# GpSimd's absolutes as minimum then maximum, sums ahead of values, and latent attention's order written out by tile form

## The chip, the cores and the metric

The kernel runs on the 8 cores of one Trainium2 chip. Each core computes 128 of the 1024 rows of the output by itself (4 sequences of 256 positions, half a sequence per core); nothing is exchanged between cores, and each loads all the weights. The metric is the device time in microseconds of the slowest core. Engine names are those of the profile: PE is TensorE, DVE VectorE, ACT ScalarE, POOL GpSimd, SPq the queue from which nearly all DMAs are issued.

## What is computed

Two gated blocks, each a cross-attention and a feed-forward. This is the reference, cut:

```python
x = x + tanh(g_xattn[0]) * L0_xattn(layernorm(x), ctx, ctx)     # 16 heads, 4 groups, rope, causal
x = x + tanh(g_ffn[0])   * L0_ffn(layernorm(x))                 # ternary weights: scale = 1/mean(|w|)
x = x + tanh(g_xattn[1]) * L1_xattn(layernorm(x), ctx)          # latent attention, 16 heads
x = x + tanh(g_ffn[1])   * L1_ffn(layernorm(x))                 # 64 experts, top 8, and a shared one

# _weight_quant of L0_ffn
scale = 1.0 / clip(mean(abs(w)), EPS, None)
wq = clip(round(w * scale), -1, 1) / scale

# L1_xattn, per head h
q_big  = rope(hidden @ Wq.T @ w_kc_q)        # 192 wide
q_r    = q_big @ W_qr;  k_r = rope(kv) @ W_kr
attn   = softmax(q_r @ k_r.T)
ctx    = attn @ rope(kv) @ w_kc_kv           # then @ Wo.T
```

The mean of |w| is taken over each of the two 1024 x 256 weights, `w1` and `w2`. Scores in L1 need only the product W_qr W_kr per head, and the output only w_kc_kv Wo: these products are "folds", 16 of them, made on TensorE from weights alone (`FOLD_KINDS`: keys with an even number, output with an odd one).

## The kernel before, in words

There is one program per core, with the order of each engine written out and semaphores between the engines. An engine runs its list strictly in order: an instruction that waits holds everything behind it.

**First attention.** Four sets of four heads. Per set: `scores` (L975), `maxima` on DVE (L1377), `exps` on ACT (L715), `turn_probs` on PE (L986), evacuation by DVE (L1384) and ACT (L722), and then sums and values on PE (`sums_or_values`, L1002; part 0 is the sums, part 1 the values). DVE inverts the sums and multiplies (`normalise_sets`, L1391 and L1393), PE projects (`wout`, L1049), DVE adds to x (L1423).

**The means of |w|.** They are shared by ACT (`absolutes`, L732, most columns) and POOL (`half_absolutes`, L557 to L559, 512 columns at a time, as max(w, 0) - w/2, that is |w|/2; `fold_half`, L563, halves the width). DVE sums what POOL leaves (`sum_absolutes`, L1403), PE adds over partitions (`weight_sum`, L1028), DVE makes the scale (`weight_scale`, L1408). In DVE's list `sum_absolutes(0)` stands ahead of the first reciprocal and of the last evacuation of the fourth set; `sum_absolutes(1)` stands after the rounding of the activations (L1440). POOL then rounds the weights (L584, L591), ACT takes their signs (L749), and PE multiplies (L1068, L1092).

**Latent attention.** Eight pairs of heads p. Their stages on PE are `heads` (L1129), `queries` (L1146 for two full tiles, L1149 for four tiles of 32 columns), `reduced` (L1167 for tiles of 64 columns, L1169 for one full tile), `scores` (L1186, tiles of 64 rows), `turned` (L1198), `values` (L1213, 64 columns), `output` (L1222). ACT copies heads (L797), takes exponentials (L789), copies reduced and values (L803, L809). DVE turns the queries (`turn`, L1498 to L1501), takes maxima (L1509), inverts sums (L1515), evacuates (L1521). POOL adds the two parts of the rope (`add_turned`, L625) and scales probabilities (`scale_probs`, L632). The order is made by a loop: at step i each engine runs its stages (`PE_ORDER`, `ACT_ORDER`, `POOL_ORDER`, `DVE_ORDER`), each for the pair p = i - `LAG[stage]`, and a written tail follows (`PE_LAST` and so on).

**Experts' first halves.** While latent attention runs, ACT rounds the first five quads of experts to the high part (`split_high`, L823, two halves per quad, waiting for the quad's DMA `e_in[q]`), and POOL forms the low part (`low_of_half`, L418). They are steps "split" and "low" of the same lists: split n and low n belong to quad n // 2.

**DMA.** SPq issues, in this order: x, constants, fold weights of pair 0, w1, w2, wout, the other fold weights, constants, then query weights 0 to 7 with expert quads 0 to 3 between them (quad p - 1 behind query weights p), the shared expert, then quads 4 to 15, which wait for rooms to come free.

Of the kernel before, what the change touches and what calls it, by code (L numbers as in the profile page):

```python
# [26 lines left out]
P = 128  # L27
# [72 lines left out]
def shape_constants(half):  # L100
# [39 lines left out]
    for name, a in (("cosq", cos), ("sinq", cross)):  # L140
# [5 lines left out]
LAG = {"heads": 0, "split": 1, "queries": 1, "reduced": 2, "scores": 3, "sums": 3, "scaled": 4, "turned": 5, "values": 6, "output": 7}  # L146


PE_ORDER = ("heads", "turned", "scores", "queries", "folds", "output", "values", "reduced")
ACT_ORDER = ("heads", "folds", "split", "scores", "values", "reduced")  # L150
POOL_ORDER = ("scaled", "queries")
DVE_ORDER = ("turned", "scores", "queries", "sums")


PE_LAST = (("turned", 4), ("scores", 6), ("reduced", 7), ("values", 3), ("scores", 7), ("output", 2), ("turned", 5),
           ("values", 4), ("output", 3), ("turned", 6), ("values", 5), ("output", 4), ("turned", 7), ("values", 6),
           ("output", 5), ("values", 7), ("output", 6), ("output", 7))
ACT_LAST = (("split", 8), ("reduced", 7), ("scores", 6), ("values", 3), ("scores", 7), ("split", 9), ("values", 4),
            ("values", 5), ("values", 6), ("values", 7))
POOL_LAST = (("scaled", 5), ("low", 7), ("scaled", 6), ("scaled", 7), ("low", 8), ("low", 9))  # L160
DVE_LAST = (("turned", 4), ("scores", 6), ("scores", 7), ("sums", 6), ("turned", 5), ("sums", 7), ("turned", 6), ("turned", 7))
LAST = HP + 1
# [8 lines left out]
FOLDED = {"scores": 2, "attn": 3, "norm": 6, "aT": 7, "h1": 11, "y": 13, "step 2": 15, "step 3": 16}  # L171
# [7 lines left out]
WARM = {"start": 18, "scores": 1, "attn": 0, "norm": 0, "gelu": 3, "y": 0, "router": 3}  # L179
# [43 lines left out]


def at_step(i, stage):
    p = i - LAG[stage]
    return (p,) if 0 <= p < HP else ()


def in_order(stages, i):  # L230

    return [(stage, p) for stage in stages for p in at_step(i, stage)]
# [14 lines left out]
def flamingo_core(nc, x, keys_in, queries_in, consts, params, wout, w1, w2, fold_w, query_w, shared, experts, out):  # L247
# [7 lines left out]
    with ExitStack() as stack:  # L255
# [216 lines left out]
        def _(sp):  # L472
# [40 lines left out]
        def _(g):  # L513
# [41 lines left out]
            def half_absolutes(dst, raw, spare):  # L555

                own(nc.gpsimd.tensor_scalar(dst, raw, 0.0, -NEG, ALU.max, ALU.min))  # L557
                own(nc.gpsimd.tensor_scalar(spare, raw, 0.5, 1.0, ALU.mult, ALU.mult))
                own(nc.gpsimd.tensor_tensor(dst, dst, spare, ALU.subtract))  # L559
# [18 lines left out]
            g.wait_ge(w2_in, 16)  # L578
            half_absolutes(spare_columns(6), w_raw[:, 1, 3 * q:4 * q], spare_columns(2))
# [57 lines left out]
            for i in range(LAST):  # L637
                for stage, p in in_order(POOL_ORDER, i):
                    stages_pool[stage](p)

                if i >= 2:
                    low_of_half(i - 2)
            for stage, p in POOL_LAST:
                stages_pool[stage](p)
# [39 lines left out]
        def _(act):  # L684
# [11 lines left out]

            def copy_folds(point, which=slice(None)):
                for n in folds_at(point, False)[which]:
                    act.wait_ge(folded, n + 1)
                    home, src = fold_home(n)  # L700
                    nc.scalar.copy(home, src).then_inc(fold_act, 1)  # L701
# [22 lines left out]
            def absolutes(n):  # L724
# [7 lines left out]
                nc.scalar.activation(spare, w_raw[:, n, 0:cols], ACT.Abs, accum_out=w_abs[:, 2 * n:2 * n + 1]  # L732
# [12 lines left out]
            copy_folds("attn")  # L745
# [14 lines left out]
            squared(xb_ready, b_var)  # L760
            signs(0, 2, HID, KD * HID).then_inc(wq_ready, 1)
            act.wait_ge(w_abs_act, 2)
            copy_folds("norm")
# [62 lines left out]
            stages_act = {"heads": evacuate_heads, "scores": exps_c, "values": evacuate_ctx, "reduced": evacuate_q}  # L826
            stages_act["split"] = lambda n: split_high(*divmod(n, 2))
            for i in range(LAST):
                for stage in ACT_ORDER:
                    if stage == "folds":  # L830
                        if f"step {i}" in FOLDED:
                            copy_folds(f"step {i}")
                    else:
                        for p in at_step(i, stage):
                            stages_act[stage](p)
            for stage, p in ACT_LAST:
                stages_act[stage](p)
# [47 lines left out]
        def _(pe):  # L885
# [25 lines left out]
            def folds(point):  # L911
                for n in range(folds_before(point), FOLDED[point]):
                    p, kind = n // len(FOLD_KINDS), FOLD_KINDS[n % len(FOLD_KINDS)]
                    pe.wait_ge(fold_in[p], 16)
                    if FOLD_BANK[n] == 3:

                        pe.wait_ge(oT_sb, KD)
# [739 lines left out]
```

## Time and profile before

| | us |
|---|---|
| median of 3 runs | 134.14 (133.80 to 134.43) |
| the profiled execution, own time | 132.91 |
| its span on the slowest core (6) | 131.1 |
| spans of all cores | 129.2 to 131.1 |

Busy shares of the span on core 6: PE 92%, PEld (weight load) 66%, DVE 64%, ACT 59%, POOL 45%. All times of rows are microseconds from the start of the core's span. A page's chain of waits follows the work that ended last back to its beginning; a wait is booked under what ended it. An engine's granted clock is given as a share of full speed, where 0.50 is 1.2 GHz and 1.00 is 2.4 GHz. The stages of the kernel lie in the span as follows: first attention to about 30, first feed-forward to about 43, latent attention from 43.2 to 84.8, the experts to the end.

### The profile page before, as it was taken

The numbers are of one execution on the slowest core, as the hardware profiler recorded it, in microseconds if no ns is written. First come the engines' busy times: TensorE is split into PE (matmuls) and PEld (weight loads), VectorE is DVE, ScalarE is ACT, GpSimd is POOL, SyncE is SP. The second block draws the span as 40 slices with busy tenths as digits, with TensorE's granted clock in tenths as the row PEclk, the third lists the DMA queues.
The fourth block names the chain that finished last, engine by engine and source line by source line (L and its number), as shares of the span: only waits on it lengthen the run. The fifth ranks groups of instructions, "written<-read, shape, count | busy, mean of one in ns | idle before, by whom it ended". The sixth has DMA issues, their size and how long they took to land.

```text
span 131.1 us, 2625 instructions; the slowest of 8 cores (129.2 to 131.1 us)
## 1 busy us (share of the span) xinstructions
PE 120.5 (92%) x888; PEld 86.3 (66%) x888; DVE 83.5 (64%) x201; ACT 77.8 (59%) x193; POOL 58.8 (45%) x97
## 2 busy tenths in 40 slices
PE   6989895799969899899999999979999999999991
PEld 2345573664636777677676667557688888888880
DVE  0948960638686474578868854357569878878521
ACT  4437998019687834755645654157398687687230
POOL 5572999991970337369887989430000000000000
PEclk9999999658999999999999999999999999999999
DMA  4799999999999999999999992000000000000001
GB/s 119 194 330 282 343 335 321 320 331 346 329 342 352 329 329 296 334 328 328 326 332 358 332 311 92 0 5 2 0 2 0 0 0 0 5 0 0 0 0 40
DMA packets 6348, 25.21 MB, mean 192 GB/s; under 512 B 704, under 2 KB 1472, under 8 KB 6080
## 3 DMA queue, kind: packets, MB, share of 16 engines
q1 hardware_dynamic: 6048, 24.89, 57.8%
q10 hardware_dynamic: 288, 0.16, 0.5%
q8 instruction: 7, 0.11, 0.3%
q14 instruction: 5, 0.04, 0.1%
HBM read 24.92 MB, written 0.13 MB: 191 GB/s over the span
## 4 chain that ended last, share of the span: by engine, by line
PE 70%; POOL 7%; DMA 7%; DVE 7%; ACT 3%; issue 2%; SPq 1%; DVEq 0%
PE pair_bank L1277 17%; PE pair_bank L1302 11%; DMA w_raw<-w 7%; PE pair_bank L1129 5%; PE pair_bank L1186 4%; PE pair_bank L1222 4%; PE pair_bank L1146 4%; PE pair_bank L1213 4%; POOL mout L557 3%; PE pair_bank L1291 3%; PE pair_bank L1198 3%; PE pair_bank L1169 2%; PE pair_bank L1149 2%; PE pair_bank L889 2%; POOL mout L559 2%
## 5 line engine op out<-in xcount | busy, mean ns | idle before, releaser
L1566 DVE TENSOR_TENSOR act_u<-silu,pair_bank 128x256 f32<-128x256 f32 x16 | 6.7, 421 | 9.0 <-ACT silu L857 8.1
L857 ACT ACTIVATE silu<-pair_bank,rstd 128x256 f32<-128x256 f32 (+1 forms) x17 | 7.8, 464 | 6.8 <-PE pair_bank L1277 6.7
L625 POOL TENSOR_TENSOR own_cos<-own_cos,partner_sin 128x384 f32<-128x384 f32 x7 | 7.0, 999 | 10.1 <-DVE partner_sin L1501 10.1
L789 ACT ACTIVATE probs_all<-pair_bank,lneg 128x256 f32<-128x256 f32 x16 | 7.5, 472 | 5.1 <-DVE lneg L1509 5.1
L946 PE MATMUL pair_bank<-filler 128*128 128x512 bf16 x25 | 8.7, 507 | 1.3 <-POOL filler L515 1.3
L1129 PE MATMUL pair_bank<-hT,query_raw 128*128 128x128 f32 x64 | 8.6, 278 | 0.6 <-ACT hT L779 0.6
L418 POOL TENSOR_TENSOR own_low<-own_quads,w_high 128x256 fp32r<-128x256 f32 x12 | 8.8, 758 | 0.0
L867 ACT COPY actT<-pair_bank 128x256 f32<-128x256 f32 x16 | 6.0, 375 | 4.5 <-PE pair_bank L1291 3.6
L1129 PEld LDWEIGHTS pair_bank<-hT,query_raw 128*128 128x128 f32 x64 | 7.8, 192 | 1.0 <-issue 1.0
L715 ACT ACTIVATE probs_all<-masked,negmax 128x256 f32<-128x256 f32 x16 | 6.8, 496 | 1.9 <-DVE negmax L1377 1.7
L1509 DVE TENSOR_REDUCE lneg<-pair_bank 128x2 f32<-128x512 f32 x8 | 5.5, 690 | 3.8 <-PE pair_bank L1186 3.8
L632 POOL TENSOR_SCALAR probs_all<-probs_all,linv 128x256 f32<-128x256 f32 x16 | 7.5, 483 | 0.8 <-DVE linv L1515 0.8
L1521 DVE COPY probsT_all<-pair_bank 128x512 f32<-128x512 f32 x8 | 5.5, 691 | 3.4 <-PE pair_bank L1198 3.4
L557 POOL TENSOR_SCALAR mout<-w_raw 128x512 f32<-128x512 f32 x3 | 5.8, 1922 | 3.2 <-DMA w_raw<-w 3.1
L1569 DVE TENSOR_TENSOR act_w<-act_u,comb 128x256 f32<-128x256 f32 x16 | 6.8, 425 | 0.5
L1377 DVE CUSTOM_DVE_ANT_0 masked<-pair_bank,c_sb 128x256 f32<-128x256 f32 x16 | 5.8, 421 | 1.9 <-PE pair_bank L975 1.9
L946 PEld LDWEIGHTS pair_bank<-filler 128*128 128x128 bf16 x25 | 3.0, 124 | 6.0 <-issue 3.9
L889 PEld LDWEIGHTS pair_bank<-fold_raw 128*128 128x128 f32 x32 | 4.8, 208 | 2.8 <-issue 2.6
L1498 DVE TENSOR_TENSOR own_cos<-pair_bank,c_sb 128x384 f32<-128x384 f32 x8 | 4.5, 558 | 2.8 <-PE pair_bank L1149 2.7
L701 ACT COPY qk_room<-pair_bank 128x256 f32<-128x256 f32 x6 | 2.3, 375 | 6.6 <-PE pair_bank L889 6.6
L1302 PE MATMUL pair_bank<-fold_raw,actT 128*128 128x256 f32 x24 | 6.2, 379 | 0.0
L1291 PE MATMUL pair_bank<-c_sb,act_w 128*128 128x128 f32 x32 | 6.2, 274 | 0.0
(244 smaller groups left out, 337.2 us busy)
## 6 DMA issues: line engine op xcount, KB each, us to landing
fold_raw<-experts SPq DMA_DIRECT2D x6, 768.0 KB, 21.3
fold_raw<-fold_w SPq DMA_DIRECT2D x8, 512.0 KB, 16.0
query_raw<-query_w SPq DMA_DIRECT2D x8, 448.0 KB, 20.4
own_quads<-experts SPq DMA_DIRECT2D x4, 768.0 KB, 20.3
query_raw<-experts SPq DMA_DIRECT2D x4, 768.0 KB, 17.1
w_raw<-w SPq DMA_DIRECT2D x2, 1024.0 KB, 11.2
w_raw<-experts SPq DMA_DIRECT2D x2, 768.0 KB, 17.7
par<-params SPq DMA_DIRECT2D x1, 640.0 KB, 15.8
```

Of the source, the lines that this page charges most:

```text
L418: return eng.tensor_tensor(quad_lo(q)[:, lo:hi], quad(q)[:, lo:hi], quad_hi(q).bitcast(F32)[:, lo:hi], ALU.subtract)
L557: own(nc.gpsimd.tensor_scalar(dst, raw, 0.0, -NEG, ALU.max, ALU.min))
L625: nc.gpsimd.tensor_tensor(own_cos[p % 2][:], own_cos[p % 2][:], partner_sin[p % 2][:], ALU.add).then_inc(roped, 1)
L632: last = nc.gpsimd.tensor_scalar(probs[p % 4][:, j], probs[p % 4][:, j], linv[:, h:h + 1], 0.0, ALU.mult, ALU.add)
L789: last = nc.scalar.activation(probs[p % 4][:, j], pair_bank[scores_pair(p)][:, j, 0:T], ACT.Exp, bias=lneg[:, h:h + 1], accum_out=lsum[:, ...
L857: nc.scalar.activation(silu[n % 2][:, 0:w], bank[n % 4][:, 0:w], ACT.Silu, scale=rstd[:]).then_inc(silu_done, 1)
L889: last = nc.tensor.matmul(dst[:, f * P:(f + 1) * P], lat(p, "wqr")[:, f * P:(f + 1) * P], lat(p, "wkr"), start=True, stop=True)
L946: nc.tensor.matmul(free_bank, filler[:, 0:P], filler[:], start=True, stop=True)
L1129: last = nc.tensor.matmul(bank[heads_bank(p)][:, j * P:(j + 1) * P], wq[:, dk, j], hT[:, dk], start=(dk == 0), stop=(dk == KD - 1))
L1277: last = nc.tensor.matmul(bank[n % 4][:, 0:w], h[:, k], src[:, k * w:(k + 1) * w], start=(i == 0), stop=(i == len(products) - 1))
L1291: last = nc.tensor.transpose(dst[:, c * P:(c + 1) * P], act_w[n % 2][:, c * P:(c + 1) * P], ident)
L1302: last = nc.tensor.matmul(acc, actT[n % 2][:, c], quad(n - 1)[:, at:at + D], start=False, stop=(n == QUADS and c == 1))
```

## The change

It has five parts.

1. POOL forms min(w, 0), then max with -1e30 (no effect on finite numbers), where it formed max(w, 0) then min; |w|/2 becomes w/2 - min(w, 0). For `w1` the two blocks of 512 columns are added before they are halved, so two negative parts, two additions, one halving and one subtraction stand for two of each of three steps and one addition. ACT's absolutes are halved in the activation (scale 0.5), so that the weight sum needs two matmuls per weight, not three, and the factor of the mean doubles.
2. The order around the end of the first attention: on PE `weight_sum(0)` goes ahead of the sums and values of sets 2 and 3, and both sets' sums go ahead of both sets' values; the fold that stood between the two `wout` matmuls goes behind them; `weight_sum(1)` goes from behind the transposes of the rounded activations to a place directly behind `wout`. On DVE the reciprocal of the first sums stays ahead of the last evacuation, its product goes behind it, and `sum_absolutes(1)` goes ahead of the addition to x. On ACT the copy of the moved fold leaves its place ahead of the table load for gelu and goes behind the first signs and squares.
3. Latent attention's order stands as a written list per engine. `queries` and `reduced` are each cut in two stages (full tiles apart from narrow ones), and the three late folds and the spread of deviations are entries of the lists.
4. Splits and lows are entries as well: ACT has split 0 and 1 directly behind the second copy of heads and ahead of the third, split 2 and 3 ahead of the fourth, split 4 to 9 between the following ones. POOL has low 0 ahead of the first addition of the rope.
5. Expert quads 0 to 3 are no longer issued between the query weights, but behind all of them and the shared expert.

```diff
+PE_LATENT = (("heads", 0), ("heads", 1), ("spread", 0), ("queries", 0), ("queries", 1), ("rest_queries", 0),
+             ("rest_queries", 1), ("heads", 2), ("fold", 13), ("heads", 3), ("fold", 14), ("queries", 2),
+             ("rest_reduced", 0), ("queries", 3), ("reduced", 0), ("rest_queries", 2), ("rest_queries", 3), ("heads", 4),
+             ("reduced", 1), ("scores", 0), ("queries", 4), ("rest_reduced", 1), ("heads", 5), ("rest_queries", 4),
+             ("scores", 1), ("reduced", 2), ("fold", 15), ("rest_reduced", 2), ("heads", 6), ("scores", 2), ("turned", 0),
+             ("rest_reduced", 3), ("queries", 5), ("rest_queries", 5), ("reduced", 3), ("values", 0), ("scores", 3),
+             ("output", 0), ("turned", 1), ("rest_reduced", 4), ("queries", 6), ("heads", 7), ("rest_queries", 6),
+             ("reduced", 4), ("values", 1), ("reduced", 5), ("scores", 4), ("rest_reduced", 5), ("turned", 2),
+             ("queries", 7), ("rest_queries", 7), ("values", 2), ("reduced", 6), ("scores", 5), ("rest_reduced", 6),
+             ("output", 1), ("turned", 3), ("output", 2), ("rest_reduced", 7), ("reduced", 7), ("scores", 6), ("turned", 4),
+             ("scores", 7), ("values", 3), ("turned", 5), ("output", 3), ("values", 4), ("turned", 6), ("values", 5),
+             ("output", 4), ("turned", 7), ("output", 5), ("values", 6), ("values", 7), ("output", 6), ("output", 7))
+ACT_LATENT = (("heads", 0), ("heads", 1), ("split", 0), ("split", 1), ("heads", 2), ("fold", 13), ("split", 2), ("split", 3),
+              ("heads", 3), ("fold", 14), ("split", 4), ("reduced", 0), ("split", 5), ("heads", 4), ("split", 6),
+              ("split", 7), ("scores", 0), ("reduced", 1), ("heads", 5), ("split", 8), ("split", 9), ("scores", 1),
...
+POOL_LATENT = (("low", 0), ("queries", 0), ("low", 1), ("queries", 1), ("low", 2), ("low", 3), ("queries", 2), ("low", 4),
...
             for p in range(HP):
                 sp.dma_start(query_raw[:, p * QRW:(p + 1) * QRW], query_w[p]).then_inc(query_in[p], 16)
-                if 1 <= p <= OWN_QUADS:
-                    sp.dma_start(quad(p - 1), experts[p - 1]).then_inc(e_in[p - 1], 16)
             sp.dma_start(sh_sb[:], shared).then_inc(sh_in, 16)
             raw = range(OWN_QUADS, OWN_QUADS + RAW_QUADS)
-            for q in range(OWN_QUADS, QUADS):
+            for q in range(QUADS):
...
+            def negative_part(dst, raw):
+                return nc.gpsimd.tensor_scalar(dst, raw, 0.0, NEG, ALU.min, ALU.max)
+
+            def half_absolutes(negative, entries, spare):
+
+                own(nc.gpsimd.tensor_scalar(spare, entries, 0.5, 1.0, ALU.mult, ALU.mult))
+                own(nc.gpsimd.tensor_tensor(negative, spare, negative, ALU.subtract))
...
-            half_absolutes(spare_columns(4), w_raw[:, 0, 2 * q:3 * q], spare_columns(6))
-            half_absolutes(spare_columns(6), w_raw[:, 0, 3 * q:4 * q], spare_columns(2))
+            negative_part(spare_columns(4), w_raw[:, 0, 2 * q:3 * q])
+            own(negative_part(spare_columns(6), w_raw[:, 0, 3 * q:4 * q]))
             own(nc.gpsimd.tensor_tensor(spare_columns(4), spare_columns(4), spare_columns(6), ALU.add))
+            own(nc.gpsimd.tensor_tensor(spare_columns(6), w_raw[:, 0, 2 * q:3 * q], w_raw[:, 0, 3 * q:4 * q], ALU.add))
+            half_absolutes(spare_columns(4), spare_columns(6), spare_columns(6))
             fold_half(spare_columns(4)).then_inc(w_folded, 1)
...
-            values(2)
             weight_sum(0)
-            values(3)
+            for part in range(2):
+                for s in range(2, SETS):
+                    sums_or_values(s, part)
             pe.wait_ge(wout_in, 16)
...
-                if k == 0:
-                    folds("attn")
-                    keep_clock(WARM["attn"], bank[5])
             last.then_inc(wout_done, 1)
+            weight_sum(1)
             folds("norm")
...
                 if s == SETS - 1:
                     sum_absolutes(0)
-                    normalise_sets(0)
+                    invert_sums_of(0)
                 evacuate_pT(s)
+            times_inverse(0)
             weight_scale(0)
-            normalise_sets(1)
+            invert_sums_of(1)
+            times_inverse(1)
+            sum_absolutes(1)
             dve.wait_ge(wout_done, 1)
```

## Rows read from the trace of the kernel before

**Rows 1.** Waits, core 6: who waited for whom, us in total, times, longest.
```profile
DVE w_abs L1403 <- POOL mout L563: 3.8, 1, 3.8
...
PE pair_bank L1028 <- DVE w_abs L1403: 1.9, 1, 1.9
```
**Rows 2.** Chain that ended last, in order of time, core 6: start, us, what.
```profile
12.35 1.94 POOL mout L557
...
21.86 0.73 POOL mout L563
...
29.71 0.51 DVE x_sb L1423 x2
...
43.21 1.13 PE pair_bank L1129 x8
...
45.45 0.45 PE pair_bank L1146 x4
...
56.04 0.64 PE pair_bank L1146 x4
...
60.78 0.37 PE pair_bank L1167 x4
...
65.12 0.22 PE pair_bank L1167 x4
...
83.74 1.08 PE pair_bank L1222 x4
```
**Rows 3.** Stretches, core 6: PE, PEld, DVE, ACT, POOL busy; granted clock, DMA share, GB/s.
```profile
23.00:24.00 1.00, 0.70 (x6) 0.73 (x6) 0.97 (x3) 0.00 (x0) 1.00 (x1) 0.89 1.03 328
...
26.00:27.00 1.00, 1.00 (x17) 0.60 (x10) 0.96 (x1) 0.00 (x0) 0.92 (x2) 0.50 1.04 356
...
30.00:31.00 1.00, 1.00 (x7) 0.34 (x4) 0.93 (x4) 0.99 (x3) 0.00 (x0) 0.69 0.98 321
```
**Rows 4.** Cores: span and mean granted clock.
```profile
core 2: 129.2 us, clock 1.000
```
**Rows 5.** Groups by line and form, POOL, 10 to 30 us: count, busy us, mean ns.
```profile
L557 POOL TENSOR_SCALAR mout<-w_raw 128x512 f32<-128x512 f32 x3 | 5.8, 1922 | 3.2 <-DMA w_raw<-w 3.1
L559 POOL TENSOR_TENSOR mout<-mout 128x512 f32<-128x512 f32 x3 | 3.8, 1277 | 0.3
...
L558 POOL TENSOR_SCALAR mout<-w_raw 128x512 f32<-128x512 f32 x3 | 1.9, 623 | 0.3
```
**Rows 6.** DMA issues, core 6: count, KB each, median us from issue to landing.
```profile
query_raw<-query_w SPq DMA_DIRECT2D x8, 448.0 KB, 20.4
own_quads<-experts SPq DMA_DIRECT2D x4, 768.0 KB, 20.3
...
sh_sb<-shared SPq DMA_DIRECT2D x1, 321.0 KB, 19.6
```
**Rows 7.** Line L491, first issue alone (query weights 0), core 6: start, landing.
```profile
L491 SPq DMA_DIRECT2D query_raw<-query_w x1: 648/648/648, 12.7 to 12.7; - x1
...
DMA to landing us min/median/max: 19.8/19.8/19.8
```
**Rows 8.** Timeline of SPq, core 6: start, us of issuing.
```profile
33.23 1.49 SPq L494 DMA_DIRECT2D sh_sb<-shared  x1
```
**Rows 9.** Line L494 (shared expert) on core 3: start, landing.
```profile
L494 SPq DMA_DIRECT2D sh_sb<-shared x1: 1197/1197/1197, 34.8 to 34.8; - x1
...
DMA to landing us min/median/max: 19.1/19.1/19.1
```
**Rows 10.** Timeline of ACT, core 6: start, us, instruction, idle before it.
```profile
45.49 0.37 ACT L797 COPY q_heads<-pair_bank 128x256 f32<-128x256 f32 x1 [0.49 <-PE pair_bank L1129]
45.76 0.62 ACT L823 CAST hi_first<-own_quads 128x512 fp32r<-128x512 f32 x1
```
**Rows 11.** Costliest groups of the page, POOL: busy us, mean ns.
```profile
L625 POOL TENSOR_TENSOR own_cos<-own_cos,partner_sin 128x384 f32<-128x384 f32 x7 | 7.0, 999 | 10.1 <-DVE partner_sin L1501 10.1
...
L418 POOL TENSOR_TENSOR own_low<-own_quads,w_high 128x256 fp32r<-128x256 f32 x12 | 8.8, 758 | 0.0
```

More of the change, by code:

```diff
@@ L142, in shape_constants @@
     return c, rope
[L146 to L157, printed above, removed]
@@ L164 @@
+FIRST_REDUCED = {p: min(("rest_reduced", "reduced"), key=lambda stage: PE_LATENT.index((stage, p))) for p in range(HP)}
 SPLIT_AT = {q - 1: q for q in range(AHEAD, QUADS)}
@@ L169 @@
 FOLDS = HP * len(FOLD_KINDS)
-FOLDED = {"scores": 2, "attn": 3, "norm": 6, "aT": 7, "h1": 11, "y": 13, "step 2": 15, "step 3": 16}
+FOLDED = {"scores": 2, "norm": 6, "aT": 7, "h1": 11, "y": 13}
 POINTS = list(FOLDED)
@@ L636, in _ @@
             stages_pool = {"queries": add_turned, "scaled": scale_probs, "low": low_of_half}
[L637 to L643, printed above, removed]
+            for stage, p in POOL_LATENT:
                 stages_pool[stage](p)
@@ L823, in split_high @@
                 nc.scalar.copy(quad_hi(q)[:, cols], quad(q)[:, cols]).then_inc(e_hi_ready, 1)
-            stages_act = {"heads": evacuate_heads, "scores": exps_c, "values": evacuate_ctx, "reduced": evacuate_q}
+            stages_act = {"heads": evacuate_heads, "scores": exps_c, "values": evacuate_ctx, "reduced": evacuate_q,
+                          "fold": copy_fold}
             stages_act["split"] = lambda n: split_high(*divmod(n, 2))
[L828 to L836, printed above, removed]
+            for stage, p in ACT_LATENT:
                 stages_act[stage](p)
@@ L909, in copy_done, with fold @@
                 pe.wait_ge(fold_dve if by_dve else fold_act, folds_by(by_dve, n + 1))
+            def fold(n, point=None):
+                p, kind = n // len(FOLD_KINDS), FOLD_KINDS[n % len(FOLD_KINDS)]
+                pe.wait_ge(fold_in[p], 16)
+                if FOLD_BANK[n] == 3:
+                    pe.wait_ge(oT_sb, KD)
+                if FOLD_BANK[n] == 6 and point == "scores":
+                    pe.wait_ge(qT_sb_act, 1)
+                elif FOLD_BANK[n] == 6:
+                    pe.wait_ge(aT_sb, 1)
+                if FOLD_BANK[n] in (4, 5) and point == "norm":
+                    pe.wait_ge(pT_sb_dve, SETS)
+                    pe.wait_ge(pT_sb_act, SETS)
+                elif FOLD_BANK[n] == 4:
+                    pe.wait_ge(tables_ready, 1)
+                if FOLD_BANK[n] == 0:
+                    pe.wait_ge(hqT_dve, 2)
+                if FOLD_BANK[n] == 1:
+                    pe.wait_ge(keys_c_sb, 1)
+                if FOLD_BANK[n] == 2:
+                    pe.wait_ge(w_scale_ready, 2)
+                copied_out(FOLD_BANK[n], n)
+                {"keys": fold_keys, "output": fold_output}[kind](p, fold_home(n)[1]).then_inc(folded, 1)
@@ L940, in folds @@
-                    copied_out(FOLD_BANK[n], n)
-                    {"keys": fold_keys, "output": fold_output}[kind](p, fold_home(n)[1]).then_inc(folded, 1)
+                    fold(n, point)
             def keep_clock(count, free_bank):
@@ L1025, in weight_sum @@
                     pe.wait_ge(w_scale_ready, 1)
-                for i, at in enumerate((2 * n, 2 * n + 1, 2 * n + 1)):
-                    last = nc.tensor.matmul(bank[2][:, n:n + 1], ones[:], w_abs[:, at:at + 1], start=(i == 0), stop=(i == 2))
+                for i in range(2):
+                    at = 2 * n + i
+                    last = nc.tensor.matmul(bank[2][:, n:n + 1], ones[:], w_abs[:, at:at + 1], start=(i == 0), stop=(i == 1))
                 last.then_inc(w_sum_ready, 1)
```

130 lines of the change are left out of this document (55 added, 75 removed).

## The prediction

> **What bounds the kernel now.** I read the chain of waits in order of time first, then the list of waits, then the stretches with the granted clock. From 12.35 to 22.59 us the chain runs through GpSimd alone [rows 2]: its halved absolutes of w1. VectorE stands for 3.8 us in front of the sum of these, and behind that sum in its queue stand the reciprocal and the last evacuation that TensorE needs; TensorE itself is idle for 1.9 us [rows 1]. After that idle time core 6's granted clock falls to 0.50, the lower of the two levels: 0.89 in the microsecond from 23, 0.69 in that from 30, 0.50 in the six between, 6.8 us in all [rows 3]. Core 2 never drops and is 1.9 us shorter [rows 4]. From 43.21 to 84.82 the chain is TensorE nearly without a break: latent attention, 41.6 us [rows 2]. The experts behind it are TensorE again, and the change leaves their code alone, so I take the time from the end of latent attention to the end as it is. The gain is then what moves 84.82.
>
> **Part by part.**
>
> *GpSimd's absolutes.* Before, the w1 chain is two rounds of 1.92 + 0.62 + 1.28, one addition of 1.28, the halving of the width at 0.73, and gaps: 10.24 us [rows 2, 5]. After, it is two negative parts at x each, three two-input steps of 1.28, one of 0.62, 0.73 and some 0.5 of gaps: 2x + 5.7. No row shows minimum then maximum. The near rows are the one-scalar-pair step with two multiplications, 0.62, and maximum then minimum, 1.92 [rows 5]; nothing in the step asks for less than 0.62 or more than 1.92. So the chain takes 6.9 to 9.5 us and ends at 19.3 to 21.9, 3.3 to 0.7 us earlier. Here a rule bears on the row. The rows show a one-input step that costs three times another one of the same size, and more than a two-input step of 1.28. The Trainium skill, GPSIMD Engine Reference, section Engine selection, says that one-input work on GpSimd goes at roughly line rate and two-input work about twice as slow; 0.62 against 1.28 agrees, 1.92 does not. By that rule alone x would be 0.62. I take 0.62 as likelier, two to one, because three of the four kinds of step seen cost what their inputs ask and only one order of compares stands out; both ends stay.
>
> *Sums ahead of values, and what moves with them.* With x = 0.62, TensorE's 1.9 us of idling and the low clock after it go. The addition to x at 29.71 [rows 2] then gains 3.3 from GpSimd, some 0.85 from the fold that no longer stands between the two projections, and an estimated 1.6 from full clock and from a reciprocal that runs beside the values: it lands near 24.0, a lead of 5.7. With x = 1.92 the idle time and the low clock remain and the lead is 0.7 plus 0.6, about 1.3. What is late next costs nothing visible: four folds and the second weight sum now stand ahead of the transposes of the rounded activations (about 3 us), but VectorE has six steps to take before these are there, about as long; VectorE's queue has the sum of w2's absolutes ahead of the addition to x, and GpSimd is through with w2 one negative part, 0.62, 1.28, 0.73 and gaps later, at 22.9 (26.7 with the slow step), about when the projection ends. So latent attention could begin 1.3 to 5.7 us earlier.
>
> *Tile forms.* Four L1146 instructions of full tiles take 0.45 behind other full tiles and 0.64 behind the 64-row scores; four L1167 take 0.22 behind values of the same 64 columns and 0.37 behind 32 columns [rows 2]. A change of form thus costs 0.19 into full tiles and 0.15 into 64 columns; into the other two forms, which the trace never shows without a change before them, I take 0.16, between zero and 0.19. I count the changes from one list entry to the next: 53 before, 40 after; into full tiles 23 to 14, 64 columns 14 to 12, 32 columns 8 to 6, 64 rows 8 to 8. Saved: 9 x 0.19 + 2 x 0.15 + 2 x 0.16 = 2.3 us (2.0 to 2.4), all of it on the path, since TensorE is the chain. 41.6 becomes 39.3.
>
> *Quads moved in the DMA queue.* This is the step that decides. The queue is full from the first microseconds on (DMA share 1.0 in [rows 3]), so a transfer lands when the bytes ahead of it have. Query weights 0 land at 12.7 + 19.8 = 32.5 [rows 7], the shared expert at 33.2 + 19.6 = 52.8 [rows 6, 8]; between lie 7 x 448 + 4 x 768 + 321 = 6529 KB [rows 6], so 322 KB per us, and a quad takes 2.39. The change puts quads 0 to 3 last among the same bytes: quad 3 now lands at 52.8, quad 2 at 50.4, quad 1 at 48.0, quad 0 at 45.6, and quad 4 behind them at 55.2 as before. The query weights land earlier (the last at 42.2), which nothing waits for. Quads 4 to 15 keep their places.
>
> *Splits and lows.* ScalarE's list has split 0, which waits for quad 0, ahead of the third copy of heads. Behind it stand all later copies and exponentials. In TensorE's list heads 3 needs that copy, since it reuses the bank of heads 2. Up to there TensorE has about 34 full instructions at 0.11, 20 narrow ones at 0.055 and two changes: 5.2 us. With a lead L it comes to heads 3 at 43.2 - L + 5.2, that is 42.7 for L = 5.7 and 47.1 for L = 1.3. ScalarE gets past its two halves and the copy at 45.6 + 1.1 + 0.35 = 47.05 [rows 10]. So TensorE goes on at 47.05 whatever the lead, if that is above 1.3; only the length of its stop differs, 4.4 us or none. From there it has 39.3 - 5.2 = 34.1 us of work and ends at 81.1, 3.6 us earlier; I take 3.5 because later splits are gated too (48.0, 50.4, 52.8, 55.2) and ScalarE then runs just ahead of TensorE. GpSimd's list has low 0 (two of 0.73) ahead of the first addition of 1.0 [rows 11]: it starts at 46.2, so the addition ends at 48.7, and TensorE asks for it at 49.0. That is hidden with 0.3 to spare.
>
> *The clock.* A stop of 4.4 us is longer than the 1.9 that brought the low level on core 6 [rows 1, 3]. The Trainium skill, TensorE: Matmul & The Clock Gate, section Why this matters for your kernels, advises against gaps between bursts of matmuls, since the clock falls back to half rate; the trace agrees, and the rule speaks against this order. Work at half rate costs half of the time it lasts. The stretch on core 6 was 6.8 us [rows 3], and part of it would lie in the stop; I take 4 us of work, 2.0 us lost, between 0 and 3.4.
>
> *Cores.* The landing of the shared expert on core 3 is 34.8 + 19.1 = 53.9 [rows 9], 1.1 us later than on core 6; the gate is later by as much there. I add 0.3, between 0 and 1.1.
>
> **The sum.** -3.5 + 2.0 + 0.3 = -1.2 us. On the span of 131.1 that is 129.9. The profiled execution took 132.9 with what lies around its span, 1.2 below the median of the runs shown; I put the difference on the median: 134.1 - 1.2 = 132.9.
>
> **The rivals.**
> *No low clock in the stop.* Either GpSimd's step stays slow, so that there is no stop, or the clock holds. Then -3.5 + 0.5 = -3.0, 131.1. For it: the 1.92 row; against: the cheap one-input step of the same size beside it.
> *Slower.* The clock stays low for all of a 6.8 us stretch of work, and on the core where the quads land latest: -3.5 + 3.4 + 1.1 = +1.0, 135.1. It decides from the point where half the low stretch plus the delay passes 3.5. For it: the slowest of eight cores sets the time, and core 6 had such a stretch; against: part of the stretch falls into the stop.
> *The quads do not gate.* They land early enough, or ScalarE's wait is short. Then the whole lead and the forms count: -5.7 - 2.3 = -8.0, 126.1. Against it stands the byte count.
> *The forms bring nothing.* The 2.3 stays because the drain is hidden elsewhere: -1.2 + 2.3 = +1.1, 135.2. Against: the same four instructions differ by 0.19 in the trace.
>
> **How the numbers follow.** The forecast holds 0.50 (own range 132.1 to 134.0), no low clock 0.30, slower 0.11, no gate 0.03, no gain from forms 0.06. A measurement of this kernel can tell about 0.5%, 0.67 us, from no change. Of the forecast's case two thirds lie beyond that: faster 0.33 + 0.30 + 0.03 = 0.66; slower 0.11 with part of the last case, 0.13; within 0.21. For 8 in 10 the range must take in the case without the low clock and reach to near 135: 130.9 to 134.8.
>
> **What would show it.** On GpSimd the new line's mean: 0.62 or 1.92. On ScalarE the longest wait of the first half ended by the DMA of own_quads, with its first cast of a quad at 45.6 (46.7 on the latest core), and TensorE idle before heads 3 until 47. The granted clock at 0.50 in the stretches from 47 to 51. Latent attention's matmuls without a stop after that, ending near 83 on the slowest core. The forecast is wrong if ScalarE's first cast comes well before 45, if the clock shows 1.00 throughout, or if TensorE waits for GpSimd or VectorE in the second half.

## The result, and the profile after

The changed kernel takes 135.09 us (median of 4; 134.86 to 135.13) where the kernel before takes 134.01 (133.8 to 134.43): ratio 1.0094 with an interval of 1.0064 to 1.0124. It is slower by about 1.1 us, and the prediction said 1.2 faster. From profile to profile the loss is larger, a span of 133.1 us on core 4 against 131.1, since the execution profiled before was quick for its kernel. The end of latent attention moved from 84.82 [rows 2] to 86.78, by the same 2.0. A ratio compares fast executions alone; a median can take in slow ones, in which a die or a single core was granted a lower clock.

The early part did nearly what was forecast. The groups of GpSimd between 10 and 30 us, core 4 (count, busy us, mean ns):

```profile
L564 POOL TENSOR_TENSOR mout<-mout 128x512 f32<-128x512 f32 x2 | 2.6, 1286 | 0.2
...
L559 POOL TENSOR_SCALAR mout<-w_raw 128x512 f32<-128x512 f32 x3 | 1.8, 613 | 3.3 <-DMA w_raw<-w 3.1
```

Minimum then maximum takes 0.61 us where [rows 5] have 1.92 for maximum then minimum. The chain on w1 ran from 13.05 to 19.96, that is 6.9 us, and VectorE's wait of 3.8 [rows 1] is 0.50. The addition to x is at 25.02 instead of 29.71 [rows 2] (VectorE, core 4: start, us, instruction, idle time before it and what ended it):

```profile
20.00 0.42 DVE L1408 TENSOR_REDUCE w_abs<-mout 128x1 f32<-128x256 f32 x1 [0.50 <-POOL mout L568]
...
25.02 0.49 DVE L1431 SCALAR_TENSOR_TENSOR x_sb<-pair_bank,tg,x_sb 128x256 f32<-128x256 f32 x1 [0.47 <-PE pair_bank L1051]
```

Heads 0 begin at 38.30 instead of 43.21 [rows 2]: a lead of 4.9. The page's granted clock in 40 slices (tenths of full speed, 3.3 us each) shows that on this core the low stretch of [rows 3] is gone; another lies in the middle:

```profile
PEclk9999999999999975799999999999999999999999
```

That one lies where the lead goes. ScalarE, core 4 (same columns):

```profile
40.36 0.37 ACT L802 COPY q_heads<-pair_bank 128x256 f32<-128x256 f32 x1 [0.27 <-PE pair_bank L1128]
47.82 1.14 ACT L828 CAST hi_first<-own_quads 128x512 fp32r<-128x512 f32 x2 [7.09 <-DMA own_quads<-experts]
48.86 0.36 ACT L802 COPY q_heads<-pair_bank 128x256 f32<-128x256 f32 x1
```

TensorE, same core:

```profile
38.30 2.02 PE L1128 MATMUL pair_bank<-hT,query_raw 128*128 128x128 f32 x16 [0.56 <-ACT hT L784]
...
43.09 0.65 PE L896 MATMUL pair_bank<-fold_raw 128*64 128x256 f32 x4
49.37 2.05 PE L1128 MATMUL pair_bank<-hT,query_raw 128*128 128x128 f32 x8 [5.63 <-ACT q_heads L802]
...
76.39 0.44 PE L1173 MATMUL pair_bank<-own_cos,qk_room 128*64 128x128 f32 x4
77.86 0.70 PE L1198 MATMUL pair_bank<-keys_c,q_pair 64*128 64x256 f32 x4 [1.03 <-ACT q_pair L808]
...
85.65 1.13 PE L1234 MATMUL pair_bank<-mout,ctxT 128*128 128x256 f32 x4
```

ScalarE stood for 7.1 us before the first cast of a quad, with the copy that heads 3 need behind it, and TensorE stood for 5.6. The other cores show the same: quad 0 landed at 46.9 to 47.8, and on each core TensorE went on 1.55 us behind its landing. The chain that ended last now leads back to that transfer, and further down to VectorE:

```profile
27.37 20.42 DMA own_quads<-experts
...
48.96 0.28 ACT q_heads L802
49.23 0.14 issue
49.37 2.05 PE pair_bank L1128 x8
...
74.77 1.09 DVE own_cos L1512
75.86 0.07 DVE linv L1522
75.94 0.03 issue
75.97 0.70 DVE lneg L1516
```

Stretches, core 4 (PE, PEld, DVE, ACT, POOL busy; granted clock, DMA share, GB/s):

```profile
46.00:48.00 2.00, 0.00 (x0) 0.00 (x0) 0.00 (x0) 0.18 (x1) 0.00 (x0) 1.00 0.98 344
48.00:49.00 1.00, 0.00 (x0) 0.00 (x0) 0.00 (x0) 1.00 (x3) 0.48 (x1) 0.65 1.04 338
49.00:52.00 3.00, 2.63 (x12) 2.66 (x13) 0.00 (x0) 2.01 (x5) 3.00 (x5) 0.50 1.01 340
52.00:55.00 3.00, 3.00 (x20) 2.45 (x20) 0.00 (x0) 0.97 (x2) 3.00 (x5) 0.50 1.00 334
55.00:56.00 1.00, 1.00 (x21) 0.80 (x20) 0.48 (x1) 0.79 (x2) 0.96 (x2) 0.94 0.95 313
```

The clock fell to the lower level while TensorE stood and stayed there until just after 55: 5.7 us of work at half rate, about 2.85 lost. From its restart at 49.37 TensorE needed 37.4 us to the end. Less 2.85 for the clock and 1.03 for the last wait, that is 33.5 us of work at full clock. Core 5 went on at the same time (49.38), but 3.3 us of its 6.8 at the low level lay in the stop, against 1.1 on core 4, and its latent attention ended 0.9 earlier, at 85.84. So the low level costs what of it falls on work.

### The profile page after: what moved, and what is told of

It reads as the page before. It is cut to its first block, busy times and chain, and to the rows that moved or that the text cites. A ratio compares the mean times of both kernels' runs of the same rounds, so it can differ in the third digit from the quotient of the medians.

```text
span 133.1 us, 2613 instructions; the slowest of 8 cores (131.2 to 133.1 us)
## 1 busy us (share of the span) xinstructions
PE 118.1 (89%) x882; PEld 86.5 (65%) x884; DVE 84.1 (63%) x201; ACT 77.8 (58%) x193; POOL 53.8 (40%) x96
## 4 chain that ended last, share of the span: by engine, by line
PE 56%; SPq 19%; DMA 15%; DVE 4%; ACT 2%; issue 2%; ACTq 0%
PE pair_bank L1280 17%; DMA own_quads<-experts 15%; PE pair_bank L1305 10%; SPq L496 10%; SPq L483 5%; PE pair_bank L1128 4%; PE pair_bank L1198 3%; PE pair_bank L1225 3%; PE pair_bank L1145 3%; PE pair_bank L1210 3%; PE pair_bank L1294 3%; PE pair_bank L1234 2%; PE pair_bank L1173 2%; SPq L488 2%; PE pair_bank L1152 2%
## 5 line engine op out<-in xcount | busy, mean ns | idle before, releaser
L1128 PE MATMUL pair_bank<-hT,query_raw 128*128 128x128 f32 x64 | 9.6, 300 | 6.2 <-ACT q_heads L802 5.6
L1128 PEld LDWEIGHTS pair_bank<-hT,query_raw 128*128 128x128 f32 x64 | 8.5, 209 | 7.2 <-issue 7.2
L423 POOL TENSOR_TENSOR own_low<-own_quads,hi_first 128x256 fp32r<-128x256 f32 x4 | 2.8, 727 | 9.5 <-ACT hi_first L828 9.5
L1198 PE MATMUL pair_bank<-keys_c,q_pair 64*128 64x256 f32 x32 | 5.6, 427 | 1.1 <-ACT q_pair L808 1.0
```

The lines of the kernel that those rows point to most:

```text
L423: return eng.tensor_tensor(quad_lo(q)[:, lo:hi], quad(q)[:, lo:hi], quad_hi(q).bitcast(F32)[:, lo:hi], ALU.subtract)
L1128: last = nc.tensor.matmul(bank[heads_bank(p)][:, j * P:(j + 1) * P], wq[:, dk, j], hT[:, dk], start=(dk == 0), stop=(dk == KD - 1))
L1198: last = nc.tensor.matmul(pair_bank[scores_pair(p)][:, j, 0:T], q_pair[p % 2][rows], keys_c[rows], start=True, stop=True)
```

## The experiments

My theory: the lead of the early parts runs into a transfer whose landing the new order has fixed at 47 to 48, and the stop costs the low clock on top. The rivals: one of the parts is slow by itself; the order of the transfers is; or the new order makes stops of its own.

| kernel | median, us | ratio to before | interval |
|---|---|---|---|
| changed kernel | 135.09 | 1.0094 | 1.0064 to 1.0124 |
| early parts alone | 128.08 / 127.94 / 127.82 | 0.9579 / 0.9602 / 0.9612 | 0.9537 to 0.9621 / 0.9546 to 0.9657 / 0.9585 to 0.9639 |
| latent order alone | 133.87 | 1.0036 | 0.9999 to 1.0074 |
| slow GpSimd step | 132.15 | 0.9888 | 0.9845 to 0.9931 |
| filled stop | 133.42 | 0.9922 | 0.9882 to 0.9961 |
| quads back | 134.09 | 1.0032 | 0.9998 to 1.0065 |
| splits late | 131.01 | 0.9822 | 0.9756 to 0.9888 |
| quads back, last splits late | 128.64 | 0.9652 | 0.9594 to 0.9710 |
| the same, old start | 128.32 | 0.9606 | 0.9558 to 0.9654 |
| the same, long old start | 127.02 / 128.20 | 0.9538 / 0.9631 | 0.9495 to 0.9581 / 0.9587 to 0.9675 |

**The early parts alone.** Latent attention's four lists and the order of the transfers are those of before.

```diff
-PE_LATENT = (("heads", 0), ("heads", 1), ("spread", 0), ("queries", 0), ("queries", 1), ("rest_queries", 0),
+PE_LATENT = (("heads", 0), ("spread", 0), ("heads", 1), ("queries", 0), ("rest_queries", 0), ("heads", 2),
...
+                if 1 <= p <= OWN_QUADS:
+                    sp.dma_start(quad(p - 1), experts[p - 1]).then_inc(e_in[p - 1], 16)
```

> The changed kernel's first two parts alone (absolutes, sums ahead of values); latent attention's lists spelled out in the order of the kernel before, quads between the query weights as before. Theory: the lead of 4.9 us in which latent attention begins reaches the end whole, since nothing in the old lists waits for a late quad: 134.0 - 4.9 = 129.1. Rival (the lead is lost to something else, the clock or the DMA queue): 132 or more.

128.08 us, 4.2% under before. Heads 0 begin at 38.58 on the slowest core, latent attention is 41.6 us long on all eight (it was 41.6 before), and no core's mean granted clock is under 0.997. So the loss sits in the latent parts, or in how they meet the lead.

**The latent order alone.** The early parts of the kernel before, everything else as changed. An extract of what is taken back:

```diff
-            weight_sum(0)
-            for part in range(2):
-                for s in range(2, SETS):
-                    sums_or_values(s, part)
+            values(2)
+            weight_sum(0)
+            values(3)
```

> The kernel before with the parts of the change that concern latent attention alone (its order on every engine and the order of the transfers); GpSimd's absolutes and the sums ahead are left as before. Theory (the stop is made by the two halves together: quad 0's landing is fixed at about 47, so the lead of 4.9 us from the early parts becomes a wait): heads 0 at about 43.2, TensorE waits under 1.5 us before heads 3 instead of 5.6, no stretch at 0.50 granted in latent attention, 132.3 us (131.3 to 133.3), that is faster than the changed kernel by some 2.8. Rival (each half has its own price; the early parts bring 5.9 and the latent order costs 7.0 wherever it begins): 141 us.

133.87 us, nowhere near 141: the two halves don't have prices that add. Without the lead TensorE has no stop before heads 3 (on core 3, one of 0.87); ScalarE waits 1.0 us for quad 0 and the copy is in time. ScalarE, core 0:

```profile
46.24 1.14 ACT L823 CAST hi_first<-own_quads 128x512 fp32r<-128x512 f32 x2 [1.02 <-DMA own_quads<-experts]
```

It was 1.6 slower than I expected and outside the range that I gave, with a cause that I had not seen coming. Stretches of core 0, then of core 2, same columns as above:

```profile
52.00:56.00 4.00, 4.00 (x40) 3.01 (x30) 2.36 (x4) 2.76 (x7) 4.00 (x7) 0.81 1.02 333
56.00:60.00 4.00, 4.00 (x35) 2.75 (x34) 2.85 (x6) 3.35 (x14) 2.70 (x6) 0.81 0.99 341
```

```profile
52.00:56.00 4.00, 4.00 (x46) 3.01 (x45) 2.42 (x5) 2.81 (x7) 4.00 (x7) 1.00 1.01 324
56.00:60.00 4.00, 3.98 (x39) 2.75 (x39) 3.41 (x7) 3.61 (x15) 3.44 (x6) 1.00 0.99 329
```

Six of the eight cores were granted 0.81 for 10 to 15 us, with TensorE busy without a pause of more than 0.15 us before and during it. On core 0 latent attention took 42.6 us, on core 2 at 1.00 40.5.

**The slow GpSimd step in the changed kernel.**

```diff
-                return nc.gpsimd.tensor_scalar(dst, raw, 0.0, NEG, ALU.min, ALU.max)
+                return nc.gpsimd.tensor_scalar(dst, raw, 0.0, -NEG, ALU.max, ALU.min)
...
-                own(nc.gpsimd.tensor_tensor(negative, spare, negative, ALU.subtract))
+                own(nc.gpsimd.tensor_tensor(negative, negative, spare, ALU.subtract))
```

> The changed kernel with maximum then minimum again on GpSimd (the subtraction turned round), all else as changed. Theory: the negative part's line takes 1.9 us in place of 0.62, latent attention begins about 3.5 us later, TensorE's stop before heads 3 shrinks from 5.6 us to about 2 or less and the granted clock stays at 1.00 after it, so the kernel with the slower GpSimd step is the faster one: 132 to 133. Rival (the stop is not what costs): 135 or more, since GpSimd's step is then only slower.

132.15 us: three steps slower by 1.3 us each make the kernel 2.9 us faster (2.1% by the ratios). GpSimd's group, then ScalarE at quad 0 and TensorE before heads 3, core 3:

```profile
L559 POOL TENSOR_SCALAR mout<-w_raw 128x512 f32<-128x512 f32 x3 | 5.8, 1918 | 2.7 <-DMA w_raw<-w 2.6
```

```profile
46.89 1.14 ACT L828 CAST hi_first<-own_quads 128x512 fp32r<-128x512 f32 x2 [3.60 <-DMA own_quads<-experts]
48.44 1.13 PE L1128 MATMUL pair_bank<-hT,query_raw 128*128 128x128 f32 x8 [2.15 <-ACT q_heads L802]
```

The quad lands at 46.89, so TensorE goes on at 48.44, again 1.55 behind it, although it came 2.6 us later; its stop is 2.15 and the clock stays at 1.00 from 44 to 72. The restart doesn't ask when the lead begins, as the prediction had it. Latent attention ends 3.1 us earlier than in the changed kernel (83.64): 2.85 of that is the clock and 0.9 the quad's earlier landing, and 0.6 goes back in the work behind the restart.

**Twenty matmuls into an unused bank in the stop.**

```diff
-             ("rest_queries", 1), ("heads", 2), ("fold", 13), ("heads", 3), ("fold", 14), ("queries", 2),
+             ("rest_queries", 1), ("heads", 2), ("fold", 13), ("filler", 20), ("heads", 3), ("fold", 14), ("queries", 2),
```

> The changed kernel with 20 matmuls of the constant filler (128x512, bf16) on TensorE behind fold 13, in the stop before heads 3; they add nothing to the result. Theory: the stop stays, heads 3 still begins at 48.5 to 49.5, but the granted clock stays at 1.00 and the 5.7 us of work at half rate become 2.9: time 132.2. Rival (the low clock is hidden behind ScalarE's later waits): no gain, 135. The price of the clock by itself is the difference to the changed kernel.

TensorE, core 7:

```profile
43.88 4.49 PE L948 MATMUL pair_bank<-filler 128*128 128x512 bf16 x20
49.03 1.13 PE L1129 MATMUL pair_bank<-hT,query_raw 128*128 128x128 f32 x8 [0.66 <-ACT q_heads L803]
```

The restart stays, the clock of this execution is 1.00 on all cores throughout latent attention, and the ratio falls from 1.0094 to 0.9922: 1.7%, some 2.3 us, where the working above gives 2.85 for core 4. The filler does not always hold the clock: in five of the ten executions one core's mean was 0.987, and that core had a span of 132.3 to 133.0 where the longest of the other five executions are 129.7 to 131.0.

**Quads back among the query weights**, the rest as changed.

```diff
+                if 1 <= p <= OWN_QUADS:
+                    sp.dma_start(quad(p - 1), experts[p - 1]).then_inc(e_in[p - 1], 16)
```

> The changed kernel with one part undone: quads 0 to 3 issued between the query weights again, as before. Theory (the quads' landing gates): split 0 finds its quad at about 36.5 and ScalarE's wait of 7.1 us is gone, TensorE comes to heads 3 at 43.8 and goes on; quad 4 still lands near 56 and stands ahead of the second exponentials, so a shorter stop of 3 to 4 us appears before scores 2, perhaps with low clock behind it. Latent attention ends at 81 to 83 in place of 86.8, time 129.5 to 131.5. Rival (the written lists themselves are worse): time at or above 134, with TensorE waiting for GpSimd or VectorE in many small pieces.

134.09 us, a miss: no wait of more than 0.34 us for quads 0 to 3 is left, and the kernel is nearly as slow. ScalarE, then TensorE, then a stretch, core 3:

```profile
57.38 1.14 ACT L830 CAST qk_high<-w_raw 128x512 fp32r<-128x512 f32 x2 [4.83 <-DMA w_raw<-experts]
```

```profile
59.64 0.78 PE L1200 MATMUL pair_bank<-keys_c,q_pair 64*128 64x256 f32 x2 [3.85 <-ACT q_pair L810]
```

```profile
60.00:62.00 2.00, 2.00 (x10) 1.35 (x9) 0.77 (x2) 0.52 (x3) 2.00 (x4) 0.50 1.11 363
```

The gate has moved to quad 4, whose splits 8 and 9 stand ahead of exponentials 1. The stop of 3.85 us is the one that I expected; what I had not priced is the clock on both sides of it. Behind it 0.50 was granted, and ahead of it cores 0 to 5 were at 0.81 from 46 or 47 on, on core 3 for 9.2 us of work, an estimated 1.3 us at the price that the old start gives further down (2.2 for 15).

**The last two splits late as well, and all splits late with the changed transfers.** The first moves splits 8 and 9 behind values 0. The second keeps the changed order of transfers and moves all ten splits and lows (first behind exponentials 0, last behind reduced 7).

```diff
-               ("split", 7), ("scores", 0), ("reduced", 1), ("heads", 5), ("split", 8), ("split", 9), ("scores", 1),
-               ("reduced", 2), ("fold", 15), ("heads", 6), ("scores", 2), ("reduced", 3), ("values", 0), ("scores", 3),
+               ("split", 7), ("scores", 0), ("reduced", 1), ("heads", 5), ("scores", 1), ("reduced", 2),
+               ("fold", 15), ("heads", 6), ("scores", 2), ("reduced", 3), ("values", 0), ("split", 8), ("split", 9), ("scores", 3),
```

> The changed kernel with quads 0 to 3 issued among the query weights again, and on ScalarE the two splits of quad 4 (8 and 9) moved from ahead of exponentials 1 to behind values 0. Theory (the new order fails only where a ScalarE split stands ahead of work that TensorE needs and its quad has not landed: quad 0 first, quad 4 once that is mended; the order by tile form itself saves its 2.3 us): no wait of ScalarE for a quad over 0.5 us, no stretch at 0.50 granted, latent attention's last matmul some 2.5 us ahead of the kernel with the early parts alone (81.1), so 125.5 us (124.5 to 127). Rival (the order by form brings nothing, only the early parts do): 128 us, as with the early parts alone. Rival (TensorE's new order makes stops of its own): 130 us or more.

> The changed kernel, its order of transfers kept (all quads behind the shared expert), with ScalarE's ten splits and GpSimd's ten lows moved behind the work that TensorE needs (first splits behind exponentials 0, last behind reduced 7). Theory (the cost lies in where the splits stand, not in the order of the transfers): TensorE does not stop before heads 3, no stretch at 0.50 granted, 128.5 us (127 to 130). Rival (the order of the transfers costs by itself, the late quads reach the experts or the query weights): 133 us or more.

The first: 128.64 us, 5.4 under quads back (5.1 by the ratios) from two list entries, but 3.1 over my 125.5. There is no wait for a quad over 0.5 us and no stretch at 0.50, yet it gains nothing over the early parts alone, which ran beside it:

> The early parts alone once more (GpSimd's absolutes, sums ahead of values; latent attention's old order, the old order of the transfers), beside the other kernels on the same chip: 128.1 us (127.5 to 128.7) on every theory; it is there to compare the kernel with the last splits late with it directly.

127.94 us. Stretches of core 2 of the kernel with the last splits late, and of core 2 with the early parts alone (from the first of their runs):

```profile
46.00:48.00 2.00, 2.00 (x30) 1.57 (x28) 1.06 (x2) 0.78 (x2) 2.00 (x3) 0.94 0.99 343
48.00:50.00 2.00, 2.00 (x15) 1.25 (x14) 1.09 (x3) 1.41 (x3) 2.00 (x4) 0.81 1.03 352
...
58.00:62.00 4.00, 4.00 (x33) 3.25 (x30) 3.12 (x6) 2.52 (x8) 3.14 (x6) 0.81 1.01 324
```

```profile
46.00:48.00 2.00, 2.00 (x22) 1.21 (x24) 1.07 (x2) 0.33 (x1) 1.22 (x2) 1.00 1.03 338
48.00:50.00 2.00, 1.67 (x16) 1.30 (x12) 1.29 (x3) 1.82 (x7) 0.60 (x1) 1.00 0.96 294
```

All eight cores fall to 0.81 at 45.6 to 47.4. The second, 131.01 us, lies between theory and rival. No stop before heads 3 is left on any core, so the splits' places were the gate. But four cores fall to 0.81, and on every core TensorE stands 2 to 3 us in three waits of scores, for copies and exponentials. On cores 3, 6 and 7 some 3.4 us at 0.50 follow the last of these waits; cores 2, 4 and 5 have the same waits and stay at 1.00. Cores 6 and 7, which had both levels, have the longest spans. The stretch behind the last wait on core 3, then on core 2:

```profile
73.00:76.00 3.00, 3.00 (x17) 1.69 (x16) 1.73 (x4) 1.29 (x6) 2.07 (x5) 0.50 0.99 320
```

```profile
73.00:76.00 3.00, 3.00 (x30) 1.97 (x26) 1.98 (x5) 2.38 (x10) 2.68 (x6) 1.00 1.03 338
```

**An old start under the new order.** The kernel with the last splits late, with TensorE's first eight entries (old start) or thirteen (long old start) in the order of before.

```diff
-PE_LATENT = (("heads", 0), ("heads", 1), ("spread", 0), ("queries", 0), ("queries", 1), ("rest_queries", 0),
-             ("rest_queries", 1), ("heads", 2), ("fold", 13), ("heads", 3), ("fold", 14), ("queries", 2),
+PE_LATENT = (("heads", 0), ("spread", 0), ("heads", 1), ("queries", 0), ("rest_queries", 0), ("heads", 2),
+             ("queries", 1), ("rest_queries", 1), ("fold", 13), ("heads", 3), ("fold", 14), ("queries", 2),
```

> The kernel with the last splits late, with the first eight groups of TensorE's latent attention in the order of before (heads 0, spread, heads 1, queries 0 and its rest, heads 2, queries 1 and its rest) and the rest by tile form. Two changes of tile form more, 0.4 us. The last kernel gained nothing over the early parts alone, and its granted clock was 0.81 from about 47 to 59 or 62 on all cores, where it is 1.00 with the early parts alone. Theory (the stretch at 0.81 answers to TensorE's denser work from 38 to 47, so an earlier part with more changes of form is spared it): granted clock 1.00 in latent attention on most cores, latent attention 39.5 us long instead of 41.2 to 42.8, 126.3 us (125.5 to 127.3). Rival (two changes of form are too few, the work stays dense and 0.81 is granted as before): 128.9 us, 0.81 on most cores. Rival (0.81 has nothing to do with the order): the clocks come out as with the early parts alone only by chance, and a kernel at 1.00 gains nothing.

> As the kernel with the old start, with the order of before kept for four groups more (folds 13 and 14, reduced 0 and its rest, heads 3), so that TensorE's work up to 45 is that of before, where the granted clock is 1.00, and that by form follows. Theory (0.81 answers to the dense work at the start): 1.00 throughout, latent attention 39.8 us long, 126.5 us (125.7 to 127.5). Rival (0.81 answers to dense work wherever it lies, so it comes later): 0.81 from some 52 on, 128.5 to 129 us. If the first is at 0.81 and this one at 1.00, the two bracket how dense the start may be.

The old start prices the 0.81 inside one execution. Span and mean granted clock by core:

```profile
core 0: 124.2 us, clock 0.998
core 1: 124.6 us, clock 1.000
core 2: 125.4 us, clock 0.987
core 3: 125.7 us, clock 0.987
core 4: 126.4 us, clock 0.977
core 5: 126.6 us, clock 0.977
core 6: 124.6 us, clock 1.000
core 7: 124.4 us, clock 1.000
```

Latent attention is 40.24 us long on cores 0, 1, 6 and 7 at 1.00; 41.4 on 2 and 3, at 0.81 for about 8 us; 42.4 on 4 and 5, at 0.81 for about 15. That is up to 2.2 us for the same program. The long old start had 1.00 on all cores of all four executions and took 127.02. To see whether that holds I ran it beside the early parts once more:

> The early parts alone, beside the kernel with the long old start, in five rounds, to settle what the order by tile form is worth where the granted clock stays at 1.00. Latent attention is 41.6 us long here on every core. 128.0 us on every theory.

> The early parts, the quads among the query weights, the last splits late, the old start, then the order by form. Its latent attention was 40.7 us long on all cores at a granted 1.00. Theory (that 0.9 us reaches the time): 127.1 us (126.7 to 127.5), its fast runs below those of the early parts alone. Rival (the granted clock falls in other executions, and the gain is gone on average): 128 us or more.

It doesn't: 128.20 against 127.82. In the profile cores 0 to 3 were at 0.81 from about 48 to 59, with latent attention 42.1 us long there and 40.7 to 41.3 on the other four. The early parts alone kept every core's mean at 0.997 or more in all 13 executions. So the version to keep is the early parts alone, 128 us, which beats both kernels; what the order by form saves comes and goes with the clock. The two sets of the long old start ran on different chips, and within each set all executions agree: cores 0 to 3 below 0.99 in all seven of the second, none in the four of the first. The early parts alone, beside the second set on the same chip, stayed at 0.997 or more.

## Why the prediction was wrong

**The step that failed is the landing of the quads in the DMA queue, and with it the restart at 47.05 in "Splits and lows".** The mechanism was right: ScalarE at split 0, TensorE before heads 3, a restart that doesn't depend on the lead (38.30 and 40.85 for heads 0 gave restarts at 49.37 and 48.44, each 1.55 behind the quad; the prediction had 1.45). The size was off. The byte count had quad 0 at 45.6, on the latest core at 46.7; it landed at 46.9 to 47.8. Query weights 0, from which the count starts, and the shared expert, on core 4 of the changed kernel:

```profile
L496 SPq DMA_DIRECT2D query_raw<-query_w x1: 708/708/708, 13.2 to 13.2; - x1
...
DMA to landing us min/median/max: 20.5/20.5/20.5
```

```profile
L497 SPq DMA_DIRECT2D sh_sb<-shared x1: 650/650/650, 26.7 to 26.7; - x1
...
DMA to landing us min/median/max: 17.6/17.6/17.6
```

The first landed at 33.7, where the sum starts from 32.5 [rows 7], one core of one execution of another kernel. The shared expert was then in time (44.3, that is 10.6 behind instead of 10.7), and quad 0 came 3.5 behind it instead of 2.39. So on core 4 about half of the error of 2.2 is the starting point and half the quad. Over the eight cores query weights 0 landed at 33.5 to 34.5, and quad 0 12.5 to 14.1 behind them where the bytes give 13.1: the mean rate held to about 1 us, the starting point was 1 to 2 us too early on every core. In the kernel before it lay anywhere from 32.2 to 34.2 over the cores; why it came later in the changed kernel stays open. In the kernel with the quads back, quad 4 landed at 55.6 to 57.4 against 55.2. TensorE went on at 49.37 on core 4, and the gain of 3.5 was 1.2.

**The terms, to the end of latent attention.** Forecast -1.2, measured +2.0: the restart 2.0 later than forecast with its cores' 0.3; the clock 2.85 instead of 2.0; a wait of 1.03 that stood nowhere in my sum; less 0.6 because the work after the restart was 33.5 instead of 34.1, and 0.1 of the allowance for later splits. -1.2 + 2.0 + 0.85 + 1.03 - 0.6 - 0.1 = +2.0. The wait of 1.03 is VectorE's: queries 7 with its own addition (1.09) stand ahead of maxima 5 at 75.97, ScalarE's exponentials come behind those, and TensorE's next scores behind the exponentials. TensorE stands for about as long at that place on every core of every kernel with the new order. From the end of latent attention on, the kernel before and the changed one both take 46.3 us, as the prediction took it. Once the sum is near zero, each of the terms decides the sign.

**The rival "Slower" came true**, with 0.11. It asked for half the low stretch plus the delay to pass 3.5: 2.85 + 2.0 = 4.85. I gave it little because part of the low stretch would lie in the stop; on core 4, which set the time, only 1.1 of 6.8 us did. That its 135.1 meets the measured 135.09 is luck: its terms were 3.4 and 1.1, and the wait of 1.03 was not among them. Nor is the length of a stop enough to forecast the level, as the prediction used it: 1.9 us of idle time brought 0.50 in the kernel before [rows 1, 3], and the stop of 2.15 in the slow step's kernel did not.

**GpSimd: right.** 0.61, a chain of 6.9 us. By the Trainium skill, GPSIMD Engine Reference, section Engine selection, one-input work goes at about line rate: 0.61 agrees, and 1.92 for the other order of the same two compares, measured again in the slow step's kernel, does not.

**Sums ahead: the lead right but for a size**, 4.7 to the addition to x instead of 5.7; w1 landed 0.7 later on this core. Together with GpSimd's part it is worth 4.6 us profile to profile in the kernel with the early parts alone (128.27 against 132.9), and some 5.4 by the ratios.

**Tile forms: a saving at full clock, smaller than forecast, and not to be had.** At 1.00 the old start needs 40.24, of which TensorE stands 1.0 in one wait near 68; the early parts alone need 41.6, with 0.5 of standing. 41.1 - 39.2 = 1.9 us for 12 changes of form fewer (counted in the lists: 53 and 41, one more than in the changed kernel and not two, as I had put down before that run); by the prediction's prices it would be 2.2. The long old start (40.7, 11 fewer) saves 1.4 by the same working instead of 2.0, and core 2 of the latent order alone (40.5, all 13 fewer) 1.6 instead of 2.3. That the clock could answer to this saving was in none of my rivals.

## What to carry to other kernels

Before an early part is made faster, follow each engine's list to the first instruction that waits for something with a landing time of its own; a lead longer than the slack there turns into a stop, and a stop can cost twice. Prefetch work that waits for a transfer belongs behind the copies that another engine needs, with room of some us for a landing worked out from bytes, since the landing that such a sum starts from moves by 1 to 2 us from core to core and from kernel to kernel. An order that packs TensorE more tightly is to be timed on all cores and more than once, with the granted clock of each beside the time.

## What was not expected of the hardware

A granted clock of 0.81, neither of the two levels of 0.50 and 1.00 (1.2 and 2.4 GHz) that the kernel before shows, in the traces of six of the nine kernels with the new order (not in the changed kernel, the slow step's and the filled stop) and in no execution of the early parts alone. It came to cores by twos (0 and 1, 2 and 3, and so on, with the same start to within half a microsecond) at 45.6 to 50.8 us, and lasted 7 to 15 us. It ended while TensorE went on without a pause, except on cores 0 to 3 of the kernel with the quads back, where 0.50 followed it. The Trainium skill, TensorE: Matmul & The Clock Gate, section Part 1, has such a level, 13/16 of full speed, from a current limit that takes a whole die and holds while the load lasts. The level agrees with these rows. That it takes a die does not: in the old start's run cores 0 and 1 stayed at 1.00 with 2 and 3 below. By the page the early parts alone, busy on all cores for 41 us, should have been at 0.81 as well; at the old start's price of 2.2 us for 15 that would be an estimated 6 us more, and they show 1.00. What in the order draws it stays open: TensorE is busy 2.00 of 2.00 us from 44 to 48 with either order, and no run here varied the matmuls' density by itself.
